# Output projection moved ahead of the far scores in one attention stage, and first rows of six layers loaded a phase early

## The chip, the cores and the metric

The kernel runs on one core of one Trainium2 chip. A core has five engines, each with its own instruction queue: TensorE (PE, with its weight loads as PEld), VectorE (DVE), ScalarE (ACT), GpSimd (POOL) and SyncE (SP, which issues the DMAs here). They meet through semaphores. The metric is the device time of one execution in microseconds; three runs of the kernel before took 7215.28, 7226.78 and 7232.24, median 7226.78.

## The reference

The reference is a post-norm transformer over x of shape (4, 1024, 128): four blocks of an attention and a feed-forward part, each added to x and followed by a layer norm. Two parts are touched.

Block 2's attention is multilevel. Each of 16 heads (width 8) looks at the last 64 keys exactly and at four levels of keys pooled over 8, 16, 32 and 64 positions, 8 keys a level; the exponentials of all levels share one denominator, and a pooled key counts as often as it has positions:

```python
for l in range(L):
    s = m * 2 ** l // p
    Kls.append(_pool(k, s)); Vls.append(_pool(v, s))
...
maxes = jnp.stack([A.max(axis=-1) for A in As], axis=-1)
mn = maxes.min(axis=-1, keepdims=True)
exps = [jnp.exp(A - mn) for A in As]
```

Block 3's feed-forward part is itself a transformer of six layers. Each layer shifts half of the channels by one token, applies a windowed attention (16 heads of width 64, windows of 32) and then a gated feed-forward part (hidden width 341) to a layer-normed, shifted x:

```python
for i in range(DEPTH):
    x = attn_layer(shift_tokens(x), Wqkv[i], q_scale[i], k_scale[i], Wo[i]) + x
    x = ffn_layer(shift_tokens(x), ln_g[i], ln_b[i], W1[i], b1[i], W2[i], b2[i]) + x
```

## The kernel before

The kernel is a chain of stages. A stage has one program for each engine and ends with a barrier of all five; SyncE also clears the semaphores of the stage before. x stays in SBUF (`x_tok`, 32 tiles of 128 tokens, and its transpose `xT`).

**Multilevel attention** (`multilevel_attention`, 2254 to 2892 us). A prologue loads twelve arrays, projects queries and keys of the first half sequence (`project`, items I0 to I7), sums xT over 8, 16, 32 and 64 positions on VectorE (`pooled`), makes the pooled keys of all tiles from these sums (`pooled_keys`, 12 chunks: three column ranges of 12, 12 and 8 tiles for each of 4 groups), and makes tile 0's scores. Then each engine walks 32 tiles (`seq`, 8 tiles a sequence, four sequences). In the step of tile t, TensorE mixes tile t-1's turned probabilities with the values (`mix`), makes the next tile's values, projects up to three items (in tiles 0, 1, 2, 5, 6 and 7 of a sequence), turns the mixed tile back (`turn_back`), turns tile t's probabilities in five pieces T0 to T4 (`turn`), makes pooled values (`extras`) and the scores of tile t+1 (`scores`: mask, near scores, far scores on pooled keys), and between the last turns transposes the finished context of tile t-1 (`turn_context`) and projects it (`out_project`). ScalarE empties the PSUM banks in the same order (two banks p_x take turns) and makes the exponentials. VectorE takes maxima, subtracts their minimum (`centre`), divides the mixed tile (`context`), writes keys and values for later tiles (`keep_extras`, `own_keys`), and adds the projected tile to x (`result`), in this order; so the maxima of tile t+1 stand behind the result of tile t-1 in VectorE's queue, and the mix of tile t waits for that result too, because both use p_o. With the change the step's scores are two functions, the near and the far ones.

**Local transformer** (`local_transformer`, from 3227 us). The token shift is made by reading rows from a copy of x in DRAM, the mirror: one half of the channels from row r, the other from row r-1. Each layer has a phase `local_attention` (32 tiles; SyncE loads the rows of a tile into one of two slots, `load`, L2272 to L2277) and a phase `gated_ffn` (8 chunks of 512 tokens, two slots, L2781 to L2786); each phase writes x into the other mirror tile by tile, and loads the next phase's weights. All three loads of rows at a phase's start (`load(0, 0)`, `load(1, 1)`) are the first instructions of SyncE in it. A hardware loop runs the pair six times.

## Time and profile before

| what | us |
|---|---|
| median of three runs | 7226.78 (7215.28 to 7232.24) |
| profiled execution | 7226.01 |
| its span | 7224.2 |
| multilevel attention, prologue and 32 tiles | 2254 to 2892 |
| first layer's start to the last layer's gff start | 3227.45 to 7084.97 |
| one layer (second to third start of loc) | 3889.45 to 4549.00 |

Over the span TensorE is busy for 84%, VectorE 68%, ScalarE 48%, GpSimd 42%. These are means over stages of different kinds; how much a stage can gain is read from its own waits. In a row of instructions the columns are start, duration, engine, line, operation, tiles (output<-inputs), shape and count, and in brackets the idle time of the engine before it with what ended it.

### The profile page before, as it was taken

The numbers are of one execution on the slowest core, as the hardware profiler recorded it, in microseconds if no ns is written. First come the engines' busy times: TensorE is split into PE (matmuls) and PEld (weight loads), VectorE is DVE, ScalarE is ACT, GpSimd is POOL, SyncE is SP. The second block draws the span as 40 slices with busy tenths as digits, with TensorE's granted clock in tenths as the row PEclk, the third lists the DMA queues.
The fourth block names the chain that finished last, engine by engine and source line by source line (L and its number), as shares of the span: only waits on it lengthen the run. The fifth ranks groups of instructions, "written<-read, shape, count | busy, mean of one in ns | idle before, by whom it ended". The sixth has DMA issues, their size and how long they took to land. (4 is left out here: it accounts for less than half of the span.)

```text
span 7224.2 us, 223906 instructions
## 1 busy us (share of the span) xinstructions
PE 6046.1 (84%) x85514; PEld 4018.9 (56%) x85514; DVE 4906.8 (68%) x8518; ACT 3472.9 (48%) x5724; POOL 3044.5 (42%) x1935
## 2 busy tenths in 40 slices
PE   7999999752997787759987997899699879978995
PEld 4666666531774555536654665566466546655663
DVE  4888888246114545458976896798489768967985
ACT  4888888211333444225543553455355435534552
POOL 0000000000001000138865884788388658847882
PEclk7999999775998987779999999999899999999998
DMA  4000000000000000013322332233233323322332
GB/s 141 18 18 18 18 20 15 15 2 24 0 0 9 2 2 2 6 40 71 74 68 59 73 75 67 62 73 72 60 72 73 76 55 73 73 65 63 75 72 57
DMA packets 383168, 335.62 MB, mean 46 GB/s; under 512 B 175527, under 2 KB 270026, under 8 KB 381642
## 3 DMA queue, kind: packets, MB, share of 16 engines
q1 hardware_dynamic: 382794, 330.40, 18.2%
q8 instruction: 264, 4.33, 0.3%
q14 instruction: 110, 0.90, 0.0%
HBM read 79.26 MB, written 50.34 MB: 18 GB/s over the span
## 5 line engine op out<-in xcount | busy, mean ns | idle before, releaser
L2684 POOL TENSOR_TENSOR loc_rnorm<-loc_floor,minus_half 128x16 f32<-128x16 f32 x384 | 1117.5, 2910 | 278.7 <-DVE loc_floor L2498 257.0
L2358 PE MATMUL loc_p_w<-layer_wqkv,loc_sT 128*128 128x512 f32 x2304 | 1175.1, 619 | 15.7 <-DVE loc_part L2485 15.0
L2676 POOL TENSOR_TENSOR loc_rot<-loc_rot,loc_part 128x512 f32<-128x512 f32 x768 | 969.3, 1282 | 139.9 <-DVE loc_part L2485 139.8
L2483 DVE TENSOR_TENSOR loc_rot<-loc_p_w,layer_table 128x512 f32<-128x512 f32 x768 | 527.0, 686 | 350.1 <-ACT loc_square L2587 306.9
L496 DVE CUSTOM_DVE_ANT_0 att_biased<-att_p_s,time_bias 128x1024 f32<-128x1024 f32 x512 | 625.5, 1222 | 176.0 <-PE att_p_s L428 99.2
L546 ACT ACTIVATE att_probs<-att_biased,att_least 128x1024 f32<-128x1024 f32 x512 | 590.7, 1154 | 179.8 <-DVE att_least L496 170.5
L2587 ACT ACTIVATE loc_square<-loc_p_w 128x512 f32<-128x512 f32 x768 | 436.3, 593 | 494.0 <-PE loc_p_w L2358 493.2
L437 PE MATMUL att_p_t<-ident,att_probs 128*128 128x128 f32 x4096 | 564.7, 275 | 26.7 <-DVE att_pT L504 14.8
L437 PEld LDWEIGHTS att_p_t<-ident,att_probs 128*128 128x128 f32 x4096 | 468.8, 141 | 168.6 <-issue 59.5
L2485 DVE TENSOR_TENSOR loc_part<-loc_p_w,layer_table 128x512 f32<-128x512 f32 x768 | 521.7, 679 | 0.0
L2358 PEld LDWEIGHTS loc_p_w<-layer_wqkv,loc_sT 128*128 128x128 f32 x2304 | 367.0, 193 | 277.2 <-ACT loc_v L2595 121.5
L2691 POOL TENSOR_TENSOR loc_qn<-loc_rot,loc_rnorm 128x1024 f32<-128x1024 f32 x192 | 491.2, 2558 | 35.0 <-POOL loc_rnorm L2684 31.2
L583 POOL COPY att_v<-v_all 128x64 f32 (+1 forms) x64 | 15.2, 237 | 1124.8 <-PE att_p_o L449 1124.8
L2492 DVE TENSOR_REDUCE loc_power<-loc_square 128x8 f32<-128x512 f32 x768 | 477.0, 662 | 0.0
L2595 ACT ACTIVATE loc_v<-loc_p_w 128x512 f32<-128x512 f32 x384 | 229.5, 598 | 467.8 <-PE loc_p_w L2358 467.8
L2425 PEld LDWEIGHTS loc_p_x<-layer_wo,loc_oT 128*128 128x128 f32 x3072 | 367.3, 196 | 151.3 <-ACT loc_oT L2575 150.2
L2575 ACT ACTIVATE loc_oT<-loc_p_x 128x512 f32<-128x512 f32 x384 | 209.1, 595 | 463.1 <-PE loc_p_x L2364 463.1
L2425 PE MATMUL loc_p_x<-layer_wo,loc_oT 128*128 128x128 f32 x3072 | 402.6, 285 | 9.5 <-ACT loc_oT L2575 9.5
L2411 PE MATMUL loc_p_o<-loc_vw,loc_pT 64*32 64x64 f32 x24576 | 339.8, 225 | 52.9 <-issue 47.9
L504 DVE COPY att_pT<-att_p_t 128x512 f32<-128x512 f32 x512 | 350.9, 685 | 2.7 <-PE att_p_t L437 2.7
L2411 PEld LDWEIGHTS loc_p_o<-loc_vw,loc_pT 64*32 64x32 f32 x24576 | 291.1, 105 | 103.1 <-issue 88.9
L428 PE MATMUL att_p_s<-att_k,att_q 72*128 (+1 forms) x1024 | 323.3, 397 | 15.3 <-DMA att_k<-k_terms 14.7
(412 smaller groups left out, 11987.4 us busy)
## 6 DMA issues: line engine op xcount, KB each, us to landing
loc_vw<-loc_v SPq DMA_DIRECT2D x3060, 64.0 KB, 2.0
loc_slot<-mirror SPq DMA_DIRECT2D x384, 32.0 KB, 1.7
mirror<-x_tok SPq DMA_DIRECT2D x192, 64.0 KB, 1.6
gff_slot<-mirror SPq DMA_DIRECT2D x96, 128.0 KB, 2.4
mirror<-x_tok SPq DMA_DIRECT2D x48, 256.0 KB, 2.3
layer_wqkv<-in_L_ffn_Wqkv SPq DMA_DIRECT2D x7, 1536.0 KB, 8.0
q_terms<-prj_parts SPq DMA_DIRECT2D x24, 384.0 KB, 3.2
att_q<-q_terms SPq DMA_DIRECT2D x64, 144.0 KB
```

The lines of the kernel that those rows point to most:

```text
L437: mm = pe.transpose(p_t[n][:, j * P:(j + 1) * P], probs[:, t % 2, kt * P:(kt + 1) * P], g.ident[:])
L496: dve.tensor_tensor_reduce(biased[:, t % 2, :], p_s[t % 2][:], g.time_bias[:, TB - 1 - t:TB - 1 - t + SEQ], 1.0, -NEG, ALU.add, ALU.min, l ...
L546: act.activation(probs[:, t % 2, :], biased[:, t % 2, :], ACT.Exp, bias=least[:, t % 2:t % 2 + 1], scale=-1.0)\
L2358: pe.matmul(p_w[n % 2][:], sT[:, s, :], wqkv[:, m * CH:(m + 1) * CH], start=True, stop=True).then_inc(s_w, 1)
L2411: mm = pe.matmul(p_o[h][w * WINDOW:(w + 1) * WINDOW, pair * LOCAL_DH:(pair + 1) * LOCAL_DH], pT[rows, pair, w * WINDOW:(w + 1) * WINDOW], ...
L2425: mm = pe.matmul(p_x[0][:, 0:D], oT[:, pair, :], wo[:, pair, :], start=(pair == 0), stop=(pair == PAIRS - 1))
L2483: dve.tensor_tensor(rot[:, m], x, cos.to_broadcast([P, HH, LOCAL_DH]), ALU.mult)
L2485: dve.tensor_tensor(part[:, m].rearrange("p h (a d) -> p h a d", a=2), swapped, sin.rearrange("p b (a d) -> p b a d", a=2).to_broadcast([P ...
L2492: dve.tensor_reduce(power[:, m * HH:(m + 1) * HH], square[:, m], AX.X, ALU.add).then_inc(s_red, 1)
L2676: pool.tensor_tensor(rot[:, m], rot[:, m], part[:, m], ALU.add).then_inc(s_add, 1)
L2684: pool.tensor_tensor(rnorm[:, half], floor_[:, half], g.minus_half[:, 0:LOCAL_HEADS], ALU.pow).then_inc(s_pow, 1)
L2691: pool.tensor_tensor(qn[:], rot[:, 0:2].rearrange("p a h d -> p (a h) d"), across(rnorm[:, 0:LOCAL_HEADS], LOCAL_DH), ALU.mult).then_inc(s ...
```

## The change

Three parts. **The layers' rows:** the slots move from the phases into the layer's own buffers (`rows` for loc, `chunk` for gff). gff's first two chunks are loaded by loc when tile 29 has been stored and the first eight tiles' stores have landed; loc's first two tiles are loaded by gff before the store of chunk 6, and for the first layer by the phase `mirror`. The phases' own first loads go. **The multilevel loop:** `turn_context` moves from between T3 and T4 to behind T1, `out_project` from the end of a step to between near and far scores, and ScalarE's copy of the context moves with them. **The multilevel prologue:** the loads of wq, bqk and wk come first, with a semaphore of their own, on which projections wait; VectorE's pooled sums stand ahead of its constants and wait for one fill of GpSimd only; four of the twelve pooled-key chunks (those of tiles 0 to 11) are made as before, the other eight behind tile 0's scores.

```diff
-        INS = 12
+        INS = 9
+        EARLY = GROUPS
...
-        BEFORE = [("I", i) for i in range(ITEMS)] + [("K", i) for i in range(len(CHUNKS))] + [("E", 0), ("E", 1), ("V", 0)]
+        BEFORE = [("I", i) for i in range(ITEMS)] + [("K", i) for i in range(EARLY)] + [("E", 0), ("E", 1), ("V", 0)]
+        BEFORE += [("K", i) for i in range(EARLY, len(CHUNKS))]
...
+                for to, of in ((wq[:], g.dram["L2_attn_wq"]), (bqk[:], g.dram["L2_attn_bq"]), (wk[:], g.dram["L2_attn_wk"])):
+                    sp.dma_start(to, of[:, :]).then_inc(s_first, 16)
...
                         turn(b, j, 1)
+                        if not first(b, j):
+                            turn_context(t - 1)
                         extras(b, "E", j, after2[1], t + 3)
                         if j == 3:
                             cleaned(b, "I7", 2)
                         if j == TB - 1:
                             cleaned(b, "I7", TB - 1)
-                        scores(t + 1, after[1])
+                        near_scores(t + 1, after[1])
+                        if not first(b, j):
+                            out_project(t - 1)
+                        far_scores(t + 1, after[1])
                         turn(b, j, 2)
                         turn(b, j, 3)
-                        if not first(b, j):
-                            turn_context(t - 1)
                         turn(b, j, 4)
-                        if not first(b, j):
-                            out_project(t - 1)
...
-                pe.wait_ge(s_in, INS * 16)
+
+                pe.wait_ge(s_first, 48)
                 for item in range(ITEMS):
                     project(None, "I", item, item, 0)
+                pe.wait_ge(s_in, INS * 16)
                 pe.wait_ge(s_xe, 1)
-                for chunk in range(len(CHUNKS)):
+                for chunk in range(EARLY):
                     pooled_keys(None, "K", chunk)
                 pe.wait_ge(s_set, 6)
...
                 extras(None, "E", 0, 0, 1)
                 extras(None, "E", 1, 1, 2)
                 values(None, "V", 0, 0, 1)
-                cleaned(None, "K", len(CHUNKS) - 1)
+                cleaned(None, "K", EARLY - 1)
                 cleaned(None, "E", 0)
-                scores(0, 0)
+                near_scores(0, 0)
+                far_scores(0, 0)
+                for chunk in range(EARLY, len(CHUNKS)):
+                    pooled_keys(None, "K", chunk)
                 sequences(pe, seq)
...
+                        if not first(b, j):
+                            keep_context(t - 1)
                         keep_turned(b, j, 2)
                         keep_turned(b, j, 3)
-                        if not first(b, j):
-                            keep_context(t - 1)
...
+                dve.wait_ge(s_first, 48)
+                dve.tensor_scalar(bqs[:], bqk[:, 0:GROUPS], SCALE, None, ALU.mult).then_inc(s_const, 1)
                 dve.wait_ge(s_in, INS * 16)
-                dve.wait_ge(s_set, 6)
-                dve.tensor_scalar(bqs[:], bqk[:, 0:GROUPS], SCALE, None, ALU.mult).then_inc(s_const, 1)
+                dve.wait_ge(s_set, 1)
+                pooled()
...
+    def load_rows(self, sp, source, t, s, s_done):
+        row = t * P + (t >> 3) + 1
+        sp.dma_start(self.rows[:, s, 0:LOCAL_DH], source[bass.ds(row, P), 0:LOCAL_DH]).then_inc(s_done, 16)
+        sp.dma_start(self.rows[:, s, LOCAL_DH:D], source[bass.ds(row - 1, P), LOCAL_DH:D]).then_inc(s_done, 16)
...
+    def load_chunk(self, sp, source, c, s, s_done):
+        row = c * CH + (c >> 1) + 1
+        sp.dma_start(self.chunk[:, s, :, 0:D // 2],
+                     source[bass.ds(row, CH), 0:D // 2].rearrange("(j p) d -> p j d", p=P)).then_inc(s_done, 16)
+        sp.dma_start(self.chunk[:, s, :, D // 2:D],
+                     source[bass.ds(row - 1, CH), D // 2:D].rearrange("(j p) d -> p j d", p=P)).then_inc(s_done, 16)
...
+                for t in range(2):
+                    ly.load_rows(sp, g.mirrors[0], t, t, s_rows)
+                sp.wait_ge(s_rows, 64)
...
-                    load(0, 0)
-                    load(1, 1)
...
+                    elif more(t, 1):
+                        sp.wait_ge(s_st, 16 * (2 * CH // P))
+                        for c in range(2):
+                            ly.load_chunk(sp, target, c, c, s_chunk)
...
-                    pe.wait_ge(s_slot[s], (k + 1) * 32)
+                    if not isinstance(t, int) or t > 1:
+                        pe.wait_ge(s_slot[s], k * 32)
...
-                load(0, 0)
-                load(1, 1)
+                for s in range(2):
+                    sp.sem_inc(s_slot[s], 32)
...
+                sp.wait_ge(s_st, 16)
+                for t in range(2):
+                    ly.load_rows(sp, target, t, t, s_rows)
```

How the instructions stand on TensorE in the second tile's step of the multilevel loop, before (`mla_p_x` are the two turning banks, `mla_p_e` the far scores, `mla_ctx` the context, L1463 and L1464 the projection):

```order
379 L1454 MATMUL mla_p_o<-ident,mla_o 128x128 x4
380 L1429 MATMUL mla_p_x<-ident,mla_probs 128x128 x8
381 L1387 MATMUL mla_p_x<-mla_wv,mla_xr 128x128 x2
382 L1403 MATMUL mla_p_s<-mla_mask,mla_ident 128x512 x4
383 L1410 MATMUL mla_p_s<-mla_k,mla_q 64x128 x32
384 L1419 MATMUL mla_p_e<-mla_kx,mla_q 64x128 x8
385 L1429 MATMUL mla_p_x<-ident,mla_probs 128x128 x8
386 L1459 MATMUL mla_p_o<-ident,mla_ctx 128x128
387 L1429 MATMUL mla_p_x<-ident,mla_probs 128x128 x4
388 L1463 MATMUL mla_p_o<-mla_bproj,ones 128x128
389 L1464 MATMUL mla_p_o<-mla_wproj,mla_ctxT 128x128
```

and the same step in the changed kernel, whose lines are numbered by its own file:

```order
380 L1458 MATMUL mla_p_o<-ident,mla_o 128x128 x4
381 L1433 MATMUL mla_p_x<-ident,mla_probs 128x128 x8
382 L1463 MATMUL mla_p_o<-ident,mla_ctx 128x128
383 L1389 MATMUL mla_p_x<-mla_wv,mla_xr 128x128 x2
384 L1405 MATMUL mla_p_s<-mla_mask,mla_ident 128x512 x4
385 L1412 MATMUL mla_p_s<-mla_k,mla_q 64x128 x32
386 L1467 MATMUL mla_p_o<-mla_bproj,ones 128x128
387 L1468 MATMUL mla_p_o<-mla_wproj,mla_ctxT 128x128
388 L1423 MATMUL mla_p_e<-mla_kx,mla_q 64x128 x8
389 L1433 MATMUL mla_p_x<-ident,mla_probs 128x128 x12
```

The context's turn now stands ahead of the pooled values (L1389), the projection ahead of the far scores, and the last three turns are one run at the step's end.

TensorE in the multilevel prologue, before (`mla_xmean` are the pooled sums, L1380 the pooled keys, L1419 tile 0's far scores):

```order
343 L1375 MATMUL mla_p_x<-xT,mla_wq 128x512 x4
344 L1375 MATMUL mla_p_x<-xT,mla_wk 128x512 x4
345 L1380 MATMUL mla_p_x<-mla_xmean,mla_wk 128x480 x8
346 L1380 MATMUL mla_p_x<-mla_xmean,mla_wk 128x320 x4
347 L1387 MATMUL mla_p_x<-mla_wv,mla_xr 128x128 x4
348 L1395 MATMUL mla_p_x<-mla_wv,mla_xs 128x128 x2
```

and in the changed kernel, as far as tile 0's first values:

```order
343 L1377 MATMUL mla_p_x<-xT,mla_wq 128x512 x4
344 L1377 MATMUL mla_p_x<-xT,mla_wk 128x512 x4
345 L1382 MATMUL mla_p_x<-mla_xmean,mla_wk 128x480 x4
346 L1389 MATMUL mla_p_x<-mla_wv,mla_xr 128x128 x4
347 L1397 MATMUL mla_p_x<-mla_wv,mla_xs 128x128 x2
348 L1405 MATMUL mla_p_s<-mla_mask,mla_ident 128x512 x4
349 L1412 MATMUL mla_p_s<-mla_k,mla_q 64x128 x32
350 L1423 MATMUL mla_p_e<-mla_kx,mla_q 64x128 x8
351 L1382 MATMUL mla_p_x<-mla_xmean,mla_wk 128x480 x4
352 L1382 MATMUL mla_p_x<-mla_xmean,mla_wk 128x320 x4
353 L1397 MATMUL mla_p_x<-mla_wv,mla_xs 128x128 x2
```

Eight of the twelve pooled-key products have moved from in front of the pooled values to behind the first scores, and so ahead of the loop's first values.

SyncE at the end of gff in the changed kernel: the loads of the next layer's rows stand between the chunk loop's branch and the last two stores.

```order
418 L2818 REGISTER_ALU
419 L2818 COMPARE_AND_BRANCH
420 L2148 DMA layer_rows<-mirror 128x64
421 L2149 DMA layer_rows<-mirror 128x64
422 L2148 DMA layer_rows<-mirror 128x64
423 L2149 DMA layer_rows<-mirror 128x64
424 L2812 DMA mirror<-x_tok 128x4x128 x2
```

In the kernel before, the two stores follow the branch directly.

## Rows read from the trace of the kernel before

**Rows 1.** The page's head.

```profile
span 7224.2 us, 223906 instructions
```

**Rows 2.** Busy time by stretch, tile loop: window and length, engines, clock, DMA.

```profile
2296.00:2860.00 564.00, 455.04 (x8080) 323.54 (x8082) 275.65 (x603) 245.45 (x415) 25.48 (x97) 0.88 0.01 2
```

**Rows 3.** Timelines at the second layer's gff start; waits of VectorE, 3780 to 7195.

```profile
4444.75 0.40 SPq L2783 DMA_DIRECT2D gff_slot<-mirror  x1
...
4449.30 0.69 DVE L2812 TENSOR_REDUCE gff_total<-gff_slot 128x4 f32<-128x512 f32 x1 [6.54 <-DMA gff_slot<-mirror]
...
DVE gff_total L2812 <- DMA gff_slot<-mirror: 38.1, 6, 6.7
```

**Rows 4.** Timeline of ScalarE at two loc starts; L2348: who waited, us and times.

```profile
3231.12 0.28 ACT L2581 ACTIVATE loc_sT<-loc_p_x 128x128 f32<-128x128 f32 x1 [0.65 <-PE loc_p_x L2348]
...
4551.98 0.28 ACT L2581 ACTIVATE loc_sT<-loc_p_x 128x128 f32<-128x128 f32 x1 [2.19 <-PE loc_p_x L2348]
...
4554.03 0.28 ACT L2581 ACTIVATE loc_sT<-loc_p_x 128x128 f32<-128x128 f32 x1 [1.78 <-PE loc_p_x L2348]
...
  ACT loc_sT L2581: 20.6, 12
```

**Rows 5.** Timeline of the multilevel prologue, all engines.

```profile
2254.88 0.42 SPq L1316 DMA_DIRECT2D mla_wv<-in_L_attn_wv  x1
...
2258.92 0.43 SPq L1316 DMA_DIRECT2D mla_maskadd<-in_c_band  x1
...
2262.11 3.78 PE L1375 MATMUL mla_p_x<-xT,mla_wq 128*128 128x512 f32 x4 [9.66 <-DMA mla_maskadd<-in_c_band]
...
2265.49 0.17 DVE L1704 TENSOR_SCALAR mla_bqs<-mla_bqk 128x4 f32<-128x4 f32 x1 [15.17 <-POOL mla_vw L1328]
...
2270.55 4.41 DVE L1605 TENSOR_REDUCE mla_by<-xT 128x512 f32<-128x4096 f32 x1
...
2280.44 10.33 PE L1380 MATMUL mla_p_x<-mla_xmean,mla_wk 128*128 128x480 f32 x24 [1.01 <-DVE mla_xmean L1622]
...
2290.67 1.49 PE L1387 MATMUL mla_p_x<-mla_wv,mla_xr 128*128 128x128 f32 x8
...
2294.74 1.09 PE L1419 MATMUL mla_p_e<-mla_kx,mla_q 128*64 128x128 f32 x16
...
2302.39 1.09 PE L1429 MATMUL mla_p_x<-ident,mla_probs 128*128 128x128 f32 x8 [3.15 <-ACT mla_probs L1550]
```

**Rows 6.** Waits of VectorE in the tile loop, 2296 to 2860: total us, times, longest.

```profile
DVE x_tok L1686 <- PE mla_p_o L1464: 184.5, 31, 8.9
```

**Rows 7.** Timeline of one lean tile.

```profile
2628.49 2.47 DVE L1647 TENSOR_REDUCE mla_top<-mla_p_s 128x4 f32<-128x512 f32 x4
...
2633.28 2.77 ACT L1550 ACTIVATE mla_probs<-mla_diff 128x1024 f32<-128x1024 f32 x3 [0.34 <-DVE mla_diff L1657]
...
2634.39 1.09 PE L1429 MATMUL mla_p_x<-ident,mla_probs 128*128 128x128 f32 x8 [1.14 <-ACT mla_probs L1550]
...
2640.32 1.09 PE L1429 MATMUL mla_p_x<-ident,mla_probs 128*128 128x128 f32 x8
...
2642.32 0.48 PE L1463 MATMUL mla_p_o<-mla_bproj,ones 1*128 1x128 f32 x2
...
2642.36 0.60 ACT L1557 ACTIVATE mla_pT<-mla_p_x 128x512 f32<-128x512 f32 x1
...
2643.38 0.29 DVE L1686 TENSOR_TENSOR x_tok<-mla_p_o,x_tok 128x128 f32 x1 [4.75 <-PE mla_p_o L1464]
```

**Rows 8.** Timeline of one tile with projections.

```profile
2516.95 0.32 PE L1444 MATMUL mla_p_o<-mla_pT,mla_vx 128*32 128x64 f32 x8 [0.59 <-DVE x_tok L1686]
...
2519.62 0.38 ACT L1540 ACTIVATE mla_vw<-mla_p_x 128x256 f32<-128x256 f32 x1
...
2529.75 1.09 PE L1429 MATMUL mla_p_x<-ident,mla_probs 128*128 128x128 f32 x8
...
2533.24 0.32 PE L1444 MATMUL mla_p_o<-mla_pT,mla_vx 128*32 128x64 f32 x8 [0.59 <-DVE x_tok L1686]
```

More of the change, by code:

```diff
@@ L1264, in multilevel_attention @@
         p_o = ph.ps("o", [P, CH])
-        s_in, s_set, s_const, s_pool, s_xe, s_xr = (ph.sem(n) for n in ("in", "set", "const", "pool", "xe", "xr"))
+        s_first, s_in, s_set, s_const, s_pool, s_xe, s_xr = (ph.sem(n) for n in ("first", "in", "set", "const", "pool", "xe", "xr"))
         s_full, s_clean = ph.two("full"), ph.two("clean")
@@ L1396, in values, with near_scores @@
                     mm.then_inc(s_full[bank], 1)
-                def scores(t, at):
+                def near_scores(t, at):
                     if not (isinstance(t, int) and t == 0):
@@ L1714, in _ @@
                     ins.then_inc(s_const, 1)
-                pooled()
-                for last in (len(CHUNKS) - 2, len(CHUNKS) - 1):
+                for last in (EARLY - 2, EARLY - 1):
                     bank, n = fill_of(None, "K", last)
@@ L2129, in __init__ @@
         self.b2 = sb("b2", [P, D])
+        self.rows = sb("rows", [P, 2, D])
+        self.chunk = sb("chunk", [P, 2, TC, D])
+    def load_rows(self, sp, source, t, s, s_done):
[8 more added lines that the diff above has]
+                     source[bass.ds(row - 1, CH), D // 2:D].rearrange("(j p) d -> p j d", p=P)).then_inc(s_done, 16)
     def load_attention(self, sp, g, layer, s_done):
@@ L2156, in mirror @@
         maskin = ph.sb("maskin", [P, 2, 2 * WINDOW])
-        s_zero, s_st, s_layer, s_rotary, s_scaled, s_kept = (ph.sem(n) for n in ("zero", "st", "layer", "rotary", "scaled", "kept"))
+        s_zero, s_st, s_layer, s_rotary, s_scaled, s_kept, s_rows = (
+            ph.sem(n) for n in ("zero", "st", "layer", "rotary", "scaled", "kept", "rows"))
         with nc.Block() as block:
@@ L2195, in local_attention @@
     ly = g.layer
-    wqkv, wo, mask16, ident16, table, kept = ly.wqkv, ly.wo, ly.mask16, ly.ident16, ly.table, ly.kept
+    wqkv, wo, mask16, ident16, table, kept, slot = ly.wqkv, ly.wo, ly.mask16, ly.ident16, ly.table, ly.kept, ly.rows
     with Phase(nc, "loc") as ph:
-        slot = ph.sb("slot", [P, 2, D])
         sT = ph.sb("sT", [P, 2, P])
@@ L2223, in local_attention @@
         p_x = [ph.ps(f"x{i}", [P, CH]) for i in range(2)]
-        s_layer, s_clear = ph.sem("layer"), ph.sem("clear")
+        s_layer, s_clear, s_chunk = ph.sem("layer"), ph.sem("clear"), ph.sem("chunk")
         s_slot, s_full, s_clean = ph.two("slot"), ph.two("full"), ph.two("clean")
@@ L2271, in _ @@
             def _(sp):
[L2272 to L2277 removed]
                 def next_load(t, s):
                     sp.wait_ge(s_full[1], use(1, "SH", t - 2) + 1)
[L2281 removed]
+                    ly.load_rows(sp, source, t, s, s_slot[s])
                 def own(t, s):
@@ L2740, in gated_ffn @@
     ly = g.layer
-    w1, b1, gain, w2, b2 = ly.w1, ly.b1, ly.gain, ly.w2, ly.b2
+    w1, b1, gain, w2, b2, slot = ly.w1, ly.b1, ly.gain, ly.w2, ly.b2, ly.chunk
     with Phase(nc, "gff") as ph:
-        slot = ph.sb("slot", [P, 2, TC, D])
         total = ph.sb("total", [P, 2, TC])
@@ L2758, in gated_ffn @@
         p_y = [ph.ps(f"y{i}", [P, CH]) for i in range(2)]
-        s_layer, s_scaled, s_slot, s_st = ph.sem("layer"), ph.sem("scaled"), ph.two("slot"), ph.sem("st")
+        s_layer, s_scaled, s_rows, s_slot, s_st = ph.sem("layer"), ph.sem("scaled"), ph.sem("rows"), ph.two("slot"), ph.sem("st")
         s_total, s_mean, s_cent, s_sq, s_power, s_var, s_rstd, s_norm = (
@@ L2780, in _ @@
             def _(sp):
-                def load(c, s):
-                    row = first_row(c)
-                    sp.dma_start(slot[:, s, :, 0:D // 2],
-                                 source[bass.ds(row, CH), 0:D // 2].rearrange("(j p) d -> p j d", p=P)).then_inc(s_slot[s], 16)
-                    sp.dma_start(slot[:, s, :, D // 2:D],
-                                 source[bass.ds(row - 1, CH), D // 2:D].rearrange("(j p) d -> p j d", p=P)).then_inc(s_slot[s], 16)
                 def body(c, s, more, ahead=True):
@@ L2790, in body @@
                         sp.wait_ge(s_cent, c + 1)
-                        load(c + 2, s)
+                        ly.load_chunk(sp, source, c + 2, s, s_slot[s])
                     sp.wait_ge(s_res, c + 1)
```

29 lines of the change are left out of this document (13 added, 16 removed).

## The prediction

> **What bounds the kernel now.** I read the views in this order: the page for the span, the busy time by stretch, then the starts of the stages in time order, then two tiles of the multilevel loop. The profiled execution took 7226.0 us against a median of 7226.8, and the span is 7224.2 [rows 1], so the sum below is made against the profile and needs no correction. The change touches two stages and the seams between a third's phases. (1) The multilevel attention: a prologue, then 32 tiles in 564 us, 17.6 each, at a mean granted clock of 0.88, so TensorE stood at the lower of its levels (1.2 of 2.4 GHz) for about a quarter of it [rows 2]. (2) The six layers of the local transformer, each a long phase ("loc") and a short one ("gff") with a barrier between: at every seam an engine stands before its first tile until rows of the mirror come back from DRAM [rows 3, 4]. A seam is serial, so what is taken out of it is taken out of the time; in the tile loop that holds only if nothing else closes the ring.
>
> **Part 1, the gff seam.** In the layer shown SyncE issues the first load at 4444.75, and VectorE's first reduction starts at 4449.30, released by that DMA: 4.55 us, of an idle time of 6.54 [rows 3]. The other 1.99 is the last store and the barrier, which stay. Over six layers the wait is 38.1 [rows 3]; less 6 x 2.0 that is 26.1. After the change both chunks are in place (issued when tile 29 is stored, two tiles ahead of the barrier), and the reduction needs only the barrier and a semaphore step, 0.15 as an estimate. 26.1 - 0.9 = 25. What follows (reduce, centre, square, power, turn) is one chain in front of TensorE, so all of it comes earlier. Late next: the load of chunk 2, which is issued behind the layer weights exactly as before and is needed two chunks later. Bounds 12 (if it were late by half) and 26.
> The Trainium skill has a rule for this term: "DMA: Bandwidth & Descriptors", section on the anatomy of one DMA, fits about 2.0 us plus the bytes over 436 GB/s, measured on another issuing path; for a load of 128 KB that is 2.3 us. By it the six waits are worth 13, not 25; the rows here show 4.55, with four such loads in a row, and the measurement decides.
>
> **Part 2, the loc seam.** Here three things must come: the row load, ScalarE's table load, and TensorE itself through the loop's branch, whose end no row shows. After its table load ScalarE still waits 2.19 us for the first turned tile in the layer shown [rows 4]. Over twelve such waits (two tiles, six layers) it is 20.6; the second ones cost 0.65 in the first layer, which I put for five layers, and 1.78 in the layer shown, where the second load was late [rows 4]: 20.6 - 5.0 = 15.6 for the first ones, and 1.1 more from the late one. TensorE's branch and its turn of the tile keep a part of that in some layers. I take 15; bounds 5 and 17. In the first layer the loads go into the phase before, beside the load of the layer's weights, and cost nothing there; in gff they are four issues of SyncE ahead of the store of chunk 6, of which the next is some 10 us away.
>
> **Part 3, the multilevel prologue.** Now TensorE starts at 2262.11, 3.2 us behind the last of twelve issues (2258.92) [rows 5]. The three loads it needs now stand first; the third is issued at 2254.88, so about 2258.1. VectorE starts at 2265.49, when GpSimd's last fill is done; spends 5.1 us on constants; and runs the pooled sums from 2270.55 until they release TensorE at 2280.44, 9.9 us [rows 5]. After the change the pooled sums wait only for the loads (2262.1) and the first fill: done at 2272.0, constants at 2277.1. Four of twelve pooled-key products take a third of 10.33 [rows 5], 3.4, so they end at 2275.5, inside the constants. The first `extras` product then starts at 2277.1 instead of 2290.67: 13.6 earlier. But the other eight products, 6.9 us, now stand on TensorE and ScalarE between tile 0's scores and its values and query projections. The distance from the end of those scores (2294.74 + 1.09) to the first turn of tile 0 (2302.39) [rows 5] is 6.6 now, and VectorE's part of it covers nothing of the 6.9, because ScalarE must empty all eight before the exponentials. 13.6 - 6.9 = 6.7; I take 6. Bounds: 13.6 if VectorE's work covered them, and -4 if all twelve products ran at twice their time (13.6 - 6.9 - 10.3).
> That last case is close to a rule of the Trainium skill, "TensorE: Matmul & The Clock Gate", section on what's actually happening: the array is throttled by default, and activity releases it. By it the first four products, which follow an idle TensorE, take 6.8 instead of 3.4 and end 1.7 behind the constants, so this part would be worth 4 rather than 6.
>
> **Part 4, the tile loop.** VectorE waits 184.5 us in 31 tiles for the output projection [rows 6], 6.0 each. This is the wait that the change removes, and most of it isn't a gain, because the next turn of the ring is close behind. Eight tiles (j = 3, 4) carry no query or key projections: call them lean. The lean tile shown runs at the full clock throughout its second half; from its maxima (2628.49) to the next (2643.38 + 0.2) it takes 15.1 [rows 7]. There the scores end at 2640.32, yet the maxima of the next tile wait until the result is added, 3.2 us later. After the change the result is added while the far scores run, so VectorE starts at once. Then the ring goes through TensorE's mix, which now waits for the copy of the last turned tile instead of the result:
> - mix to ScalarE's copies of the mixed tile and the values: 2516.95 to 2519.62 + 0.38, 3.05 [rows 8];
> - exponential to the first turn: 2633.28 to 2634.39, 1.1 [rows 7];
> - first turn to the end of the scores: 2634.39 to 2640.32, 5.9, plus the output projection that now stands in front of the far scores, 2642.32 to the result at 2643.38 less a step, 0.9 [rows 7];
> - end of scores to the last copy: 2640.32 to 2642.96, 2.65 [rows 7]; the step to the mix, 0.1 as an estimate.
> Sum 13.7 against 15.1: 1.4 gained. VectorE's own ring is shorter (2628.49 to 2634.39, 5.9, then 6.8, then a step): 12.9. A lean tile that now lies partly at the lower level costs more than 15.1 (the mean of all tiles is 17.6) and gains more if its shorter idle time keeps the clock up: up to 3.8. I take 1.8, the nearer to the row: 8 x 1.8 = 14.4.
> The other 24 tiles: mix to mix is 16.29 (2516.95 to 2533.24), and mix to the second pair of turns 12.80 [rows 8]. Now 12.80 + 0.9 + 2.65 + 0.1 = 16.45: 0.16 worse, since the projection goes from a place where its wait was shared to one on the ring. 24 x 0.16 = 3.8; bounds 0 and 24 x 0.9 = 22. So the loop gives 14.4 - 3.8 = 10.6; bounds -10 and 30. The context's turn moved ahead of `extras` costs nothing: that product waits for ScalarE's copy of the first turn anyway, and ScalarE's copy of the context moves between copies that wait for TensorE.
>
> **Sum.** 25 + 15 + 6 + 10.6 = 56.6 from 7226.0: 7169.
>
> **Rivals.**
> (a) *The whole wait goes.* If the mix's new release were early, each tile would gain the 3.2 us between scores and maxima, less 0.9: 31 x 2.3 = 71 instead of 10.6, and the time is 7109. For it: the 184.5 us of waiting end, every time, with that projection. Against: the rings above close at 13.7 and 16.45. 5%.
> (b) *Only the seams count.* Tile loop and prologue give nothing or lose up to 10, because the moved projection and the deferred products fall at the lower clock: 7226 - 40 = 7186, to 7196. For it: the quarter of the loop at 1.2 GHz, where TensorE alone bounds a tile and reordering it buys nothing. 10%.
> (c) *The seams are not DMA-bound.* The loads come early, but TensorE and VectorE stand for the branch or for code, so 40 becomes 5 to 10: 7226 - 5 - 10 = about 7210 to 7215. For it: the end of the branch isn't in a row. Against: the releaser of gff's first reduction is a DMA in all six layers [rows 3], and ScalarE is past the branch and its table load when it begins the waits of [rows 4]. 4%.
> (d) *Slower: the turned context holds up the scores.* TensorE now stops ahead of `extras` for VectorE's context, which is VectorE's last step after five subtractions. If it comes later than ScalarE's copy, extras, masks and scores of the next tile all wait, in 31 tiles. The point from which this decides is 56.6 / 31 = 1.8 us a tile past the copy; at 3 us past it the loop loses 93 and its own 10.6: 7226 - 46 + 93 = 7273. Against: VectorE starts each tile earlier in relation to TensorE than now. 3%.
>
> **How the numbers follow.** The forecast, 7150 to 7192, holds 78%; 7169 is its middle. To get 8 in 10 with the unknown bounds I add the near edge of (b) and some clock gain: 7143 to 7196, which leaves out (a), (c), (d) and tails. Runs of this kernel lie within 0.2% of each other (14.5 us), and that is what a measurement can tell: below 7212 is faster (forecast, (a), (b), part of (c)): 93%; 7212 to 7241: 4%; above: 3%.
>
> **What would show it.** Right: in gff VectorE's first reduction starts within 0.3 us of the barrier; in loc ScalarE's first copy follows its table load within 1 us; the first `extras` product starts near 23 us after the stage's first load, not 36.7; VectorE's wait for the projection falls from 184.5 to under 20, the lean tiles' pitch to 13.5 to 15, and that of the others stays at 16.3 to 16.5. Wrong: a new wait of the maxima on far scores as long as the old one; a wait of `extras` on the context; a granted clock in the loop below 0.85; a late chunk 2 in gff.

## The result: faster than the forecast's range

The changed kernel takes 7137.35 us (median of four runs, 7130.43 to 7144.26) against 7227.86 for the kernel before (four runs, 7215.28 to 7232.24): ratio 0.9878, 95% interval 0.986 to 0.9895. The forecast was 7169, with a range down to 7143. The sign was right; by the ratio the gain is about 88 us, where 57 were forecast. This section goes through the trace after by the groups that stand ahead of the prediction.

**Where the time came from.** The page of the changed kernel, its head [rows 1]:

```profile
span 7140.7 us, 223931 instructions
```

The span fell by 83.5. For the tile loop I use one yardstick from here on: tiles 1 to 31, from the maxima of tile 1 to those of the last tile (tile 0 is left to the prologue). Busy time by stretch of the kernel before in that window; the columns are window and length, the busy time and instructions of TensorE, its weight loads, VectorE, ScalarE and GpSimd, then the granted clock, DMA share and GB/s:

```profile
2311.22:2841.22 530.00, 428.34 (x7600) 305.28 (x7600) 259.43 (x570) 230.64 (x392) 24.66 (x94) 0.88 0.01 2
```

The same of the changed kernel [rows 2]:

```profile
2300.11:2797.39 497.28, 401.37 (x7590) 288.68 (x7591) 264.15 (x570) 227.48 (x389) 24.66 (x94) 0.93 0.01 2
```

32.7 us less, where the forecast had 10.6 for this loop; the granted clock rose from 0.88 to 0.93. A granted 0.5 is the lower of the two levels (1.2 of 2.4 GHz), so twice the missing share is the time spent there: 2 x 0.12 x 530 = 127 us before, 2 x 0.07 x 497 = 70 after. A stretch at the lower level is called a low stretch below.

**The seams.** Timeline at the second layer's gff start of the changed kernel, and VectorE's waits from 3730 to 7110 [rows 3]:

```profile
4391.33 0.36 SPq L2331 DMA_DIRECT2D mirror<-x_tok  x1
4393.35 0.69 DVE L2835 TENSOR_REDUCE gff_total<-layer_chunk 128x4 f32<-128x512 f32 x1 [2.05 <-SPq L2816]
...
DVE gff_total L2835 <- SPq L2816: 12.3, 6, 2.1
```

No DMA stands ahead of the first reduction any more; the releaser is SyncE's first instruction of the phase (L2816 counts the slots up). The six waits went from 38.1 to 12.3: 25.8, for 25 forecast. ScalarE at the second loc start, and who waited for TensorE's turn of the rows [rows 4]:

```profile
4493.62 1.28 ACT L2608 ACT_TABLE_LOAD   x1 [14.09 <-issue]
4494.91 0.28 ACT L2608 ACTIVATE loc_sT<-loc_p_x 128x128 f32<-128x128 f32 x1
4495.76 0.28 ACT L2608 ACTIVATE loc_sT<-loc_p_x 128x128 f32<-128x128 f32 x1 [0.57 <-PE loc_p_x L2375]
...
  ACT loc_sT L2608: 3.6, 7
```

The first copy follows the table load at once, and the waits went from 20.6 to 3.6: 17, for 15.

**The multilevel prologue.** Timeline of the changed kernel; its first load is issued at 2249.19 [rows 5]:

```profile
2249.19 0.35 SPq L1313 DMA_DIRECT2D mla_wq<-in_L_attn_wq  x1
...
2265.64 1.49 DVE L1633 TENSOR_TENSOR mla_xmean<-mla_xsum,mla_mean_of 128x1280 f32<-128x1280 f32 x1
...
2267.23 3.67 PE L1382 MATMUL mla_p_x<-mla_xmean,mla_wk 128*128 128x480 f32 x8 [1.41 <-DVE mla_xmean L1633]
...
2272.72 1.13 PE L1389 MATMUL mla_p_x<-mla_wv,mla_xr 128*128 128x128 f32 x8 [1.81 <-DVE mla_vx L1726]
...
2277.81 6.68 PE L1382 MATMUL mla_p_x<-mla_xmean,mla_wk 128*128 128x480 f32 x16
2277.92 2.49 DVE L1658 TENSOR_REDUCE mla_top<-mla_p_s 128x4 f32<-128x512 f32 x4 [1.91 <-PE mla_p_e L1423]
...
2291.28 1.09 PE L1433 MATMUL mla_p_x<-ident,mla_probs 128*128 128x128 f32 x8 [3.15 <-ACT mla_probs L1559]
```

The first `extras` product starts 23.5 after the first load (forecast 23), the eight late key products take 6.7 (6.9), and tile 0's first turn comes 42.1 after the first load: 48.4 before, so 6.3 earlier (6).

**The tile loop's waits.** VectorE from 2278 to 2825 [rows 6]:

```profile
DVE mla_vx L1648 <- PE mla_p_x L1389: 100.1, 32, 10.2
DVE x_tok L1697 <- PE mla_p_o L1468: 69.4, 32, 4.0
DVE mla_bias_sum L1681 <- PE mla_p_o L1458: 59.1, 26, 8.9
DVE mla_top L1658 <- PE mla_p_e L1423: 31.6, 32, 4.3
```

The same three others before, from 2296 to 2860:

```profile
DVE mla_vx L1637 <- PE mla_p_x L1387: 79.3, 32, 3.5
DVE mla_bias_sum L1670 <- PE mla_p_o L1454: 12.2, 4, 5.0
DVE mla_top L1647 <- PE mla_p_e L1419: 6.3, 2, 4.3
```

The wait for the projection did not fall under 20 as forecast, but from 184.5 to 69.4, and the others grew: VectorE isn't the ring, so it waits for TensorE in other places. One lean tile of the changed kernel [rows 7]:

```profile
2477.22 2.49 DVE L1658 TENSOR_REDUCE mla_top<-mla_p_s 128x4 f32<-128x512 f32 x4 [0.72 <-PE mla_p_e L1423]
...
2482.65 2.51 ACT L1559 ACTIVATE mla_probs<-mla_diff 128x1024 f32<-128x1024 f32 x3
...
2483.75 1.10 PE L1433 MATMUL mla_p_x<-ident,mla_probs 128*128 128x128 f32 x8 [0.69 <-ACT mla_probs L1559]
...
2485.70 0.71 PE L1389 MATMUL mla_p_x<-mla_wv,mla_xr 128*128 128x128 f32 x4 [0.69 <-ACT mla_pT L1566]
...
2489.40 0.29 DVE L1697 TENSOR_TENSOR x_tok<-mla_p_o,x_tok 128x128 f32 x1 [1.73 <-PE mla_p_o L1468]
...
2490.20 1.09 PE L1433 MATMUL mla_p_x<-ident,mla_probs 128*128 128x128 f32 x8
2490.41 2.49 DVE L1658 TENSOR_REDUCE mla_top<-mla_p_s 128x4 f32<-128x512 f32 x4 [0.72 <-PE mla_p_e L1423]
```

Maxima to maxima is 13.2, where the ring was worked out at 13.7, and the result is added (2489.40) ahead of the scores' end, as forecast. TensorE stands idle 0.69 us for the exponentials and 0.69 ahead of `extras`. Now the same two waits in a lean tile before:

```profile
2649.49 1.09 PE L1429 MATMUL mla_p_x<-ident,mla_probs 128*128 128x128 f32 x8 [2.32 <-ACT mla_probs L1550]
2651.68 1.23 PE L1387 MATMUL mla_p_x<-mla_wv,mla_xr 128*128 128x128 f32 x4 [1.10 <-ACT mla_pT L1557]
```

2.32 and 1.10, and the `extras` product behind them takes 1.23 instead of 0.71: the lower level has begun. So single tiles differ by more than the ring does. Single tiles before: three lean ones, two with projections [rows 8]:

```profile
2483.60:2500.06 16.46, 12.16 (x249) 8.88 (x249) 8.62 (x20) 6.44 (x11) 0.82 (x3) 0.90 0.01 2
2500.06:2516.72 16.66, 12.35 (x249) 9.13 (x249) 8.63 (x21) 6.43 (x11) 0.82 (x3) 0.90 0.01 2
2628.49:2643.59 15.10, 11.95 (x249) 9.45 (x249) 8.63 (x21) 6.43 (x11) 0.82 (x3) 0.91 0.01 2
...
2516.72:2533.01 16.29, 13.32 (x255) 9.26 (x255) 8.62 (x20) 8.27 (x14) 0.85 (x4) 1.00 0.01 3
2676.52:2694.36 17.84, 14.88 (x255) 10.09 (x255) 8.62 (x20) 8.27 (x14) 0.82 (x3) 0.90 0.01 2
```

And after, one lean tile and two with projections:

```profile
2477.22:2490.41 13.19, 10.81 (x251) 8.29 (x250) 8.73 (x20) 6.21 (x11) 0.82 (x3) 1.00 0.01 2
...
2490.41:2506.84 16.43, 13.32 (x257) 9.26 (x256) 8.82 (x20) 8.27 (x14) 0.84 (x4) 1.00 0.01 2
2640.82:2657.19 16.37, 13.26 (x257) 9.27 (x256) 8.82 (x19) 8.27 (x14) 0.82 (x3) 1.00 0.01 2
```

The first two lean tiles before are the usual ones: seven of the eight take 16.4 or more at a clock of 0.9 or less, and the 15.1 that the forecast took as the price of all was the best of them. After, six of eight stand at 13.2 to 13.5 with the clock at 1.00.

### The profile page after: what moved, and what is told of

It is laid out like the page before. It is cut to its first block and busy times, and to the rows that moved or that the text cites. A ratio compares the mean times of both kernels' runs of the same rounds, so it can differ in the third digit from the quotient of the medians.

```text
span 7140.7 us, 223931 instructions
## 1 busy us (share of the span) xinstructions
PE 6014.5 (84%) x85514; PEld 3994.5 (56%) x85514; DVE 4915.9 (69%) x8518; ACT 3471.2 (49%) x5724; POOL 3045.1 (43%) x1935
## 5 line engine op out<-in xcount | busy, mean ns | idle before, releaser
L428 PE MATMUL att_p_s<-att_k,att_q 72*128 (+1 forms) x1024 | 323.7, 398 | 15.6 <-DMA att_k<-k_terms 15.1
```

## The experiments

Three theories of the loop's surplus. **Clock:** the reorder shortens TensorE's idle time in the lean tiles, and the clock then stays up there and behind. **Ring:** the chain of waits itself is that much shorter, whatever the clock. **Hand-over:** the eight late key products of the prologue let the loop start in another state. "Stage" is the multilevel stage, first load to the first load of the next; "loop" is tiles 1 to 31, with its granted clock. Times are medians; ratios are to the runs of the kernel before on the same chip.

| kernel | us | ratio (95%) | stage | loop | clock |
|---|---|---|---|---|---|
| before | 7227.86 | | 637.8 | 530.0 | 0.88 |
| the change | 7137.35 | 0.9878 (0.986 to 0.9895) | 601.1 | 497.3 | 0.93 |
| e1 loop alone | 7176.42 | 0.9938 (0.9922 to 0.9955) | 590.4 | 482.4 | 0.97 |
| e2 rows alone | 7177.63 | 0.9945 (0.9928 to 0.9961) | 631.9 | 528.0 | 0.88 |
| e3 prologue alone | 7212.24 | 0.9989 (0.9979 to 0.9998) | 625.0 | 525.5 | 0.88 |
| e4 six fills, lean tiles | 7196.88 | 0.9971 (0.9958 to 0.9983) | 624.5 | 518.4 | 0.91 |
| e5 fills in every tile | 7143.57 | 0.99 (0.9883 to 0.9916) | 603.3 | 499.1 | 0.98 |
| e6 change, keys early | 7126.42 | 0.9875 (0.9858 to 0.9891) | 583.6 | 481.8 | 0.97 |
| e7 change, projection last | 7174.38 | 0.9936 (0.9913 to 0.9959) | 624.5 | 523.1 | 0.89 |
| e8 change, context behind extras | 7144.26 | 0.99 (0.9884 to 0.9917) | 597.0 | 493.0 | 0.95 |
| e9 the change again (one run) | 7128.8 | | 587.5 | 485.9 | 0.96 |
| e10 e6 with fills | 7105.09 | 0.9828 (0.9811 to 0.9844) | 581.2 | 483.6 | 0.99 |
| e11 e6 without the loop's branch | 7113.52 | 0.9854 (0.9835 to 0.9873) | 570.7 | 473.3 | 0.97 |
| e12 both | 7096.06 | 0.9824 (0.9808 to 0.9841) | 567.6 | 470.7 | 1.00 |

**The three parts, each alone (e1, e2, e3).** In e1 the loop's edit of the diff alone:

```diff
+                        if not first(b, j):
+                            turn_context(t - 1)
                         extras(b, "E", j, after2[1], t + 3)
...
-                        scores(t + 1, after[1])
+                        near_scores(t + 1, after[1])
+                        if not first(b, j):
+                            out_project(t - 1)
+                        far_scores(t + 1, after[1])
                         turn(b, j, 2)
                         turn(b, j, 3)
-                        if not first(b, j):
-                            turn_context(t - 1)
                         turn(b, j, 4)
-                        if not first(b, j):
-                            out_project(t - 1)
...
```

> The kernel before with the tile loop's edit alone (context turned and copied early, scores split in two, output projection between them); prologue and rows as before. My forecast gave this part 10.6 us: 7216. The trace of the whole change gave the loop's tiles 1 to 31 32.7 us. Clock theory (the shorter wait for the exponentials in the eight lean tiles leaves TensorE's granted clock at the upper level, there and in the tiles behind): lean tiles at 13.2 to 13.5 us, at most 80 us of the loop at the lower level (before 136), about 30 us in all: 7197. Ring theory (the same chain of waits is shorter, whatever the clock): also about 30, but with low stretches as many as before. Hand-over theory (the deferred key products of the prologue set the loop's clock right, not the reorder): about 10 us, 7216, and lean tiles that still hold a low stretch each.

In e2 the hunks of `layer`, `mirror`, `local_attention` and `gated_ffn` alone:

```diff
+                            for c in range(2):
+                                ly.load_chunk(sp, target, c, c, s_chunk)
...
-                load(0, 0)
-                load(1, 1)
+                for s in range(2):
+                    sp.sem_inc(s_slot[s], 32)
```

> The kernel before with the early rows alone (both seams), multilevel stage as before. Forecast: gff seams 25 and loc seams 15, together 40: 7187. From the trace of the whole change: 25.8 and 14.1. Rival, that part of this is given back inside the layers (a late chunk 2, a late third row load, stores behind the new issues): 25 to 30, 7197 to 7202, with the bodies of loc or gff longer by as much.

In e3 the hunks of the prologue alone, with the scores in one piece:

```diff
-        INS = 12
+        INS = 9
+        EARLY = GROUPS
...
                 scores(0, 0)
+                for chunk in range(EARLY, len(CHUNKS)):
+                    pooled_keys(None, "K", chunk)
```

> The kernel before with the multilevel prologue's edit alone (own first loads, pooled sums first, eight of twelve key products late), loop and rows as before. Forecast: first extras product at 23 us after the stage's first load instead of 36.7, first turn of tile 0 earlier by 6, time less by 6: 7220. Hand-over theory: about 20 us more than that from the loop, 7200, with the lean tiles under 14 us. Clock and ring theories: lean tiles as before (16.4), nothing beyond the 6, though low stretches may shift by a tile.

Measured, (1 - ratio) x 7222.27: e1 45, e2 40, e3 8; their sum 93 against 88 for the whole, inside its interval (76 to 101). So the parts add up. Rows and prologue came in at 40 and 8 for 40 and 6; the loop gave 45 for 10.6. Loop of e1:

```profile
2311.68:2794.06 482.38, 384.77 (x7590) 277.25 (x7591) 263.81 (x571) 227.30 (x389) 24.85 (x94) 0.97 0.01 2
```

47.6 us shorter than before, at 0.97. The hand-over theory falls: without the prologue's edit the loop gains more, and with that edit alone (e3) its clock stays at 0.88. Clock and ring theory both wanted some 30 here, and the fall of the time at the lower level from 127 us to 2 x 0.03 x 482 = 29 speaks for the clock. So do the tiles: from one maxima to the next, the eight lean tiles of e1 are 27 us shorter together than before, and the 22 others 21, though on the whole the new order makes the ring of those no shorter.

**Keeping TensorE busy in the old order (e4, e5).** The kernel before, and in the place where it waits for the first exponentials, matmuls whose result is overwritten (e4: six, lean tiles only; e5: as shown):

```diff
+                    if n == 0:
+                        bank = fill(b, f"T{n}", j)
+                        for _ in range(10 if j in (3, 4) else 5):
+                            pe.matmul(p_x[bank][:].rearrange("p (a n) -> p a n", a=GROUPS), ident16[:], mask16[:].to_broadcast([P, GROUPS, WIDE]),
+                                      start=True, stop=True)
                     pe.wait_ge(s_exp, t * 3 + (n // 2 + 1))
```

> The kernel before, order of work unchanged, with six extra bf16 matmuls of 512 columns in each of the eight lean tiles, put where TensorE waits for the first exponentials (2.3 us idle there at the full clock; six take about 1.6 us), into a bank that the turned tile then overwrites. The result isn't changed by them. Clock theory: the lean tiles lose their low stretch and take 15.0 to 15.2 us instead of 16.4 to 16.9 (8 x 1.4 = 11), and the tiles with j = 5 to 7 behind them lose some of theirs (17.8 to 16.4): 11 to 20 us less, 7207 to 7216. Ring theory: nothing, or up to 8 x 1.6 = 13 us more: 7227 to 7240.

> The kernel before, order unchanged, with extra bf16 matmuls (512 columns, 0.21 us each in the run with six) ahead of the first turn of every tile: ten in the lean tiles, where 2.31 us stand idle, five in the others, where 1.36 do. The result isn't changed by them. Six in the lean tiles alone left 1.02 us idle there, a low stretch still began behind most of them, and the loop took 532 us. Clock theory: with 0.2 to 0.3 us left the low stretches go but for those at the loop's branch (at most 50 us of the loop low, from 136), lean tiles 14.9 to 15.1, j = 6 at 16.2, loop 510 to 520, time 7195 to 7205. Ring theory: low stretches as before, each tile that holds one longer by up to 2 us; loop 545 to 570, 7222 to 7250.

e4 missed what the clock theory expected of the lean tiles: with six fills 1.0 us or more of idle time was left ahead of the first turn and 1.0 to 1.2 ahead of `extras`, and seven of eight still held a low stretch, at 16.6 or more; one ran at clock 1.00 and took 14.88. Its loop was shorter by 11.6, all of it in other tiles: the lean ones took 2.4 more together. Its time, 7196.88, is below what either theory expected, and its stage explains 13 of the 21 us that the ratio gives (on the rest, see Open). e5 settles it. Its TensorE in a lean tile:

```profile
2487.51 2.32 PE L1428 MATMUL mla_p_x<-mla_mask,mla_ident 128*128 128x512 bf16 x10
2489.75 1.09 PE L1434 MATMUL mla_p_x<-ident,mla_probs 128*128 128x128 f32 x8
2491.94 0.71 PE L1387 MATMUL mla_p_x<-mla_wv,mla_xr 128*128 128x128 f32 x4 [1.10 <-ACT mla_pT L1562]
```

The first turn waits for nothing, and the `extras` product takes 0.71. Its tiles (one lean, one with projections) and its loop:

```profile
2483.85:2498.87 15.02, 13.06 (x259) 9.36 (x259) 8.61 (x20) 6.43 (x11) 0.82 (x3) 1.00 0.01 2
2498.87:2515.17 16.30, 14.41 (x260) 9.72 (x260) 8.63 (x21) 8.28 (x14) 0.84 (x4) 1.00 0.01 3
...
2305.63:2804.76 499.13, 422.25 (x7790) 293.44 (x7790) 259.67 (x571) 229.74 (x392) 24.68 (x94) 0.98 0.01 2
```

190 matmuls more (7790 for 7600), and 30.9 us less, with no wait of the old order removed: the lower level alone was worth that, at least. With tile 0 the loop is 512.8, where the clock theory expected 510 to 520 and the ring theory 545 to 570; so the ring alone is out as the cause. (The whole time, 7143.57, is some 50 below the nearer forecast; see Open.) And the two tiles give the old order's price at the full clock: 15.0 and 16.3; the lean tile of e4 without a low stretch took 14.88.

The fills also brought something of their own. In eight tiles of e5 (j = 2, 3 and 4 of the last three sequences, but for tile 12) TensorE stands 1.2 to 2.1 us for nothing that the profile shows, as here in a lean tile at the full clock:

```profile
2606.62 0.24 PE L1449 MATMUL mla_p_o<-mla_pT,mla_vx 128*32 128x64 f32 x1 [1.53 <-issue]
2602.98:2618.66 15.68, 12.96 (x259) 9.39 (x259) 8.63 (x21) 6.42 (x11) 0.82 (x3) 1.00 0.01 2
```

In the six of them that hold no low stretch this makes some 8 us, so 30.9 is less than what the clock gave back.

**Taking the change apart (e6, e7, e8, e9).**

```diff
-        EARLY = GROUPS
+        EARLY = 12
```

> The changed kernel with all twelve pooled-key products ahead of the extras again (one constant). Forecast's sizes: the extras start 5 us later (10.3 us of products from 17.9 on, where now four of them lie inside the constants), tile 0 takes 15.3 instead of 22.2: 2 us better, 7135. Hand-over theory (the eight late products set the phase in which the clock falls in the loop; loop alone held 41 us of low stretches, the whole change 78): 10 to 15 us better, 7122 to 7127. If the phase is chance, the low stretches come out at any value from 40 to 80 and the time goes with it.

> The changed kernel once more, unedited, for a second trace of its loop. In the first trace the loop held 78 us of low stretches and took 519.5 us; the two kernels with the same loop and all key products early held 41 us (497). If the late key products set this, the loop comes out at 515 to 520 again, with low stretches behind tiles 16 and 24; if it is the chance of where the clock falls, it may come out anywhere from 503 (22.2 of tile 0 and 481) to 520.

e6's first maxima came 33.5 after the stage's first load (28.7 with late keys), its tile 0 took 15.3 instead of 22.2: 2.1 better, as the forecast's sizes say. Its stage was shorter by 17.5 than the change's first trace, but only by 3.9 than the second one (e9, unedited). The same program gave loops of 497.3 and 485.9 at 0.93 and 0.96, so which tiles fall to the lower level differs from execution to execution (or from chip to chip, which these two traces don't tell apart); e6's 10 to 15 of the hand-over theory are not shown, and the whole-time ratios of e6 and the change are equal. What these loops of one order give is the price of the clock. The loop of e6:

```profile
2298.66:2780.50 481.84, 383.98 (x7590) 276.83 (x7591) 263.80 (x570) 227.19 (x389) 24.78 (x94) 0.97 0.01 2
```

The change's first trace has 497.3 with 70 us at the lower level, e6 481.8 with 29, so the price is (497.3 - 481.8) / (70 - 29) = 0.38 us for each, an estimate from clocks of two digits. e5 against the kernel before gives 30.9 / (127 - 20) = 0.29, and 0.36 with the 8 us of its new waits added.

```diff
-                        if not first(b, j):
-                            out_project(t - 1)
                         far_scores(t + 1, after[1])
                         turn(b, j, 2)
                         turn(b, j, 3)
                         turn(b, j, 4)
+                        if not first(b, j):
+                            out_project(t - 1)
```

> The changed kernel with the output projection back behind the last turned tile; the context stays turned early. Forecast: VectorE waits for the projection again (6 us a tile, from 1.3 us of the scores' end to the result), lean tiles at the old ring, 15.0 at the full clock; the loop loses what the reorder gave. Clock theory adds the low stretches of the lean tiles: 16.4 to 16.9 with 2.3 us idle ahead of their first turn. Lean 8 x 3.2 = 26 and others about 0 to 10: 7163 to 7175. Rival, that turning the context early is what gave the gain: 7137 to 7142.

e7's loop is at 523.1 again, clock 0.89. In a lean tile of it, TensorE's wait for the exponentials:

```profile
2503.45 1.09 PE L1433 MATMUL mla_p_x<-ident,mla_probs 128*128 128x128 f32 x8 [2.31 <-ACT mla_probs L1559]
```

So it is the projection's place that takes the 2.3 us of idle time out of lean tiles (0.69 in the change), because VectorE begins the maxima, and ScalarE the exponentials, without waiting for it; the early context alone gives nothing that is seen. In e8 the context's turn goes behind `extras`:

```diff
-                        if not first(b, j):
-                            turn_context(t - 1)
                         extras(b, "E", j, after2[1], t + 3)
...
+                        if not first(b, j):
+                            turn_context(t - 1)
```

> The changed kernel with the context's turn behind the extras product instead of ahead of it, so that it no longer fills TensorE's wait for ScalarE's copy of the first turned tile (0.7 us idle there now, 1.1 to 1.2 before). Forecast: it was free there, so it now costs its 0.27 us on the ring in 31 tiles: 8, 7145. Clock theory: the idle time goes back to about 1.0 us in every tile, some low stretches return to the lean tiles (each 1.5 us or more): 10 to 25 more in all, 7147 to 7162. Rival, that VectorE's context is late and held up the extras: faster, 7130 or less.

Its tiles are 0.10 longer each (13.30 and 16.54 for 13.19 and 16.43), not 0.27. The low stretches that the clock theory expected in its lean tiles did not come: one of eight holds one, in the change two of eight. Its 49 us at the lower level lie between those of the two traces of the change (70 and 39), and so does its stage, 597.0. Inconclusive in the time; in the tiles the place ahead of `extras` is worth 0.1.

**Going on (e10, e11, e12).** Fills on top of e6 (two in lean tiles, five in others), the loop over sequences written out, and both:

```diff
         def sequences(eng, seq):
-            seq(0)
-            with eng.Fori(0, BATCH - 1) as i:
-                seq(i + 1)
+            for i in range(BATCH):
+                seq(i)
```

> The changed kernel with all twelve key products early, and extra bf16 matmuls ahead of the first turn: two in the lean tiles (0.7 us idle there), five in the others (1.36). The result isn't changed by them. Clock theory: low stretches are left at the loop's branch and the stage's start alone (15 to 25 us), j = 0, 1, 2 and 5 to 7 at their full-clock pitch; the loop 3 to 10 us below the 497.2 of the kernel without them: multilevel stage 575 to 581 (583.6 without). Rival, that the first turn now comes late because TensorE is busy when the exponentials arrive: 31 x 0.2 us longer, 590. The stages behind may shift with the program's length, as they did in the run with the fills in the order of before, so the stage is compared, not the whole time.

> The changed kernel with all twelve key products early and the loop over sequences written out four times, so that no engine branches inside the stage. At its two returns (tiles 16 and 24) TensorE now stands 4 us longer than in other tiles and a low stretch of 6.8 follows; these tiles take 23.0 and 23.4 instead of 16.5. If both come from the branch: 13 us less, 7110 to 7115, stage 570. If the code of a sequence has to be fetched anyway, with or without a branch: no difference, 7126.

> Both edits together: no branch, and the fills. Clock theory: the loop holds low stretches at its start alone (under 15 us); full-clock pitches sum to 8 x 13.3 + 20 x 16.3 + 3 x 15.4 = 479 for tiles 1 to 31, less than the 482 of the kernel with early keys by what branch and low stretches hold there, so if both are gone 455 to 465; stage 555 to 570. If the additional code brings waits for instructions of its own: not below the better of the two edits alone.

e10's clock rose to 0.99, but its loop did not get shorter. Six tiles of j = 5 and 6 take 16.8 to 18.3 at clock 1.00, for 16.4; in five of them TensorE stands 0.4 to 1.6 us for nothing that the profile shows, as in e5. One of these:

```profile
2487.71 0.60 PE L1397 MATMUL mla_p_x<-mla_wv,mla_xs 128*128 128x128 f32 x3 [1.57 <-issue]
2481.25:2499.52 18.27, 14.67 (x262) 9.80 (x261) 8.82 (x19) 8.27 (x14) 0.84 (x4) 1.00 0.01 2
```

That takes back what the clock gave. e11 removes the loop's returns. TensorE at the mix of tile 16, first in the change, then in e11:

```profile
2543.98 0.32 PE L1448 MATMUL mla_p_o<-mla_pT,mla_vx 128*32 128x64 f32 x8 [3.60 <-issue]
```

```profile
2536.18 0.32 PE L1447 MATMUL mla_p_o<-mla_pT,mla_vx 128*32 128x64 f32 x8 [0.73 <-issue]
```

The wait falls from 3.60 to 0.73, tile 16 from 23.4 to 16.5, the stage to 570.7, as expected of the branch. e12 is the best version: 7096.06, ratio 0.9824, below both kernels, though only 3 us of its lead over e11 lie in the stage; its loop of 470.7 runs at 1.00 but isn't the 455 to 465 hoped for, since waits like those of e10 came with it (tiles 15 to 20).

## Why the prediction was off, step by step

**Right.** The gff seam (25 for 25.8), the loc seam (15 for 17 of ScalarE's waits; with gff, 40 for 40 in e2), the prologue (6 for 6.3, and 8 in e3 with 1 to 15). The rule of the Trainium skill quoted for the gff seam, "DMA: Bandwidth & Descriptors", would have had 13; the measured 25.8 decides. Rival (d) didn't come: TensorE waited for VectorE's context once, 1.0 us, in the loop. The four terms came to 25.8 + 17 + 6.3 + 32.7 = 81.8 of the span's 83.5, where 56.6 were forecast; 22 of the 25 us between them are the loop's.

**Wrong: the size of the tile loop's term.** It said 8 x 1.8 for the lean tiles, 24 x 0.16 lost in the others, sum 10.6. The ring parts of it hold. At clock 1.00 a lean tile goes from 15.0 (e5) to 13.2 to 13.4, 1.65 x 8 = 13; a tile with projections from 16.30 to 16.43 and from 16.23 to 16.37 (e5 and the change, j = 5 and 6), 0.14 x 22 = 3 lost if the others are like these; 10 together. What failed is the sentence "I take 1.8, the nearer to the row": it left 0.4 us a lean tile for the clock (3 us in all) and nothing in the other tiles. Measured: e1's 47.6 less 10 is 38, and 127 - 29 = 98 us fewer at the lower level at 0.38 each is 37. The two agree; at e5's 0.29 the 98 us would be 28, so the size of the clock's part is known to about a quarter. In the first trace of the change it is 32.7 less 10, 23, for 57 fewer: 22.

The row chosen misled: the 15.1 tile was taken for its clean second half, and seven of eight lean tiles cost 1.3 or more above it. The mean clock of 0.88 in [rows 2] showed 2 x 0.12 x 564 = 135 us at the lower level, and at 0.38 each 51 us were at stake, more than the ring could give. Rival (b) even used it the wrong way round: the lower level was taken as given, where "reordering it buys nothing", while the order itself caused most of it, by 2.3 us of idle time for the exponentials and 1.1 ahead of `extras` in most lean tiles.

On that the Trainium skill has a sentence: "TensorE: Matmul & The Clock Gate", section on a second failure mode, describes a kernel, there one that cycles through PSUM banks, in which short, frequent idle times between groups of matmuls make the clock swing. The trace agrees: the waits of 2.3 and 1.1 us in the lean tiles go with 0.88, the 0.69 and 0.69 of the change with 0.93 to 0.97. The page's section on terms prices throttled time at about half of it; here it was 0.38, perhaps because other engines' time covers a part, which no run shows.

**Wrong, without weight:** VectorE's wait for the projection (under 20 forecast, 69.4 measured). It moved to where VectorE waits anyway.

**Open.** In e5 the time fell by 72 (ratio 0.99), of which the stage explains 34. Another 36 came in the six loc phases, whose code is the same (first to last TensorE instruction, summed: 3264.9 for 3300.8). Their middle tiles take the same time in both (tiles 7 to 29: 350.9); the beginnings and ends, which run once a layer, are shorter. In those phases the idle time of TensorE that ends for nothing that the profile shows fell from 89 to 66. All four programs with fills are shorter outside the stage: e4 by 21 and e5 by 48 against the kernel before, e10 by 8 against e6, e12 by 11 against e11. So of these the stage is to be compared, not the whole time. That the longer program moves code to other addresses would fit, but wasn't tried. The change itself isn't touched by this: outside the stage its trace lies within 5 us of that of e2, and those of e1 and e3 within 3 of the kernel before.

## What to carry to other kernels

Where a stretch runs at a mean clock well under 1, work out the time at the lower level and what it costs before any ring, and ask of a reorder first whether it shortens the bound engine's idle time per round. Take the price of a round from the usual round, not from the cleanest one, and price old and new at the same clock. Matmuls with no use, in a wait that is there anyway, are a cheap test of how much of a loop is clock; compare the loop alone, as they can shift other stages too.

## What was not expected of the hardware

190 additional matmuls made a loop 30.9 us shorter (e5). The same program spent 70 and 39 us of the loop at the lower level in two executions (0.93 and 0.96). A return of the loop cost TensorE 3.6 us at the next mix where the written-out code had 0.73, and tiles 16 and 24 took 23.4 and 25.4 for 16.5, low stretches behind it included (6.8 us in tile 16, 14.6 in tile 24). With the fills, eight tiles of e5 and five of e10 gained a wait of 0.4 to 2.1 us that ends for nothing that the profile shows.
